# A sparse-attention search on one core: PSUM banks dealt out anew, three operations moved by a slot

**Trace summary.** One profiled execution on the slowest core, in us unless ns is written; L12 is line 12 of the kernel. 1 busy time (PEld: TensorE's weight loads), 2 busy tenths in 40 slices (PEclk: granted clock), 3 DMA queues, 4 the chain that ended last, 5 costly groups with the idle time before them and its releaser, 6 DMA issues. The chain is left out here.

```text
span 3379.8 us, 65802 instructions
## 1 busy us (share of the span) xinstructions
PE 2695.8 (80%) x16015; PEld 1056.6 (31%) x16015; DVE 2311.1 (68%) x4828; ACT 2148.2 (64%) x4878; POOL 1170.4 (35%) x2719
## 2 busy tenths in 40 slices
PE   6989888998636857888878878787887875888888
PEld 4555556775401211111111111111111241222234
DVE  3666653334646878778787787787876456888745
ACT  2555533333388868888878888887885244777710
POOL 0000000000057656676666766666666000000000
PEclk8999999998755566655555565655556687999988
DMA  3000000001700000000100000001000033111100
GB/s 91 2 2 2 3 2 1 1 0 62 248 18 28 23 23 21 28 21 25 30 21 25 25 26 26 21 25 30 21 25 18 6 114 108 39 37 38 31 1 25
DMA packets 130629, 109.33 MB, mean 32 GB/s; under 512 B 14792, under 2 KB 129640, under 8 KB 130224
## 3 DMA queue, kind: packets, MB, share of 16 engines
q1 hardware_dynamic: 130224, 105.30, 10.3%
HBM read 61.60 MB, written 42.47 MB: 31 GB/s over the span
## 5 line engine op out<-in xcount | busy, mean ns | idle before, releaser
L1414 ACT ACTIVATE se_junk<-se_score,se_nt 128x512 bf16<-128x512 f32 x1024 | 725.1, 711 | 77.9 <-POOL se_nt L1175 49.1
L1159 POOL TENSOR_TENSOR se_work<-se_side,se_score 128x512 f32<-128x512 bf16 x512 | 586.0, 1163 | 167.0 <-DVE se_ext L1472 158.4
L1550 DVE TENSOR_SCALAR se_drop<-se_g_p 128x512 bf16<-128x512 f32 x512 | 352.3, 688 | 202.4 <-PE se_g_p L1355 193.3
L1434 ACT ACTIVATE se_w<-se_h_p 128x512 f32<-128x512 f32 x512 | 300.8, 587 | 292.8 <-PE se_h_p L1365 292.4
L1465 DVE TENSOR_SCALAR_CACHE_REDUCE se_score<-se_cb 128x512 f32<-128x512 f32 x512 | 347.4, 681 | 132.6 <-PE se_cb L1333 118.9
L1355 PE MATMUL se_g_p<-se_stack_q,se_stack_k 54*128 54x512 bf16 x512 | 287.1, 561 | 169.7 <-DVE se_drop L1550 163.1
L1418 ACT ACTIVATE se_side<-se_score,se_level 128x512 bf16<-128x512 f32 x512 | 362.3, 712 | 3.5 <-POOL se_level L1181 2.9
L1875 DVE TENSOR_REDUCE dn_stat<-dn_s_p 128x2 f32<-128x1024 f32 x256 | 306.2, 1220 | 58.4 <-PE dn_s_p L1814 53.8
L1472 DVE MAX8 se_ext<-se_work 128x8 f32<-128x512 f32 x512 | 344.7, 685 | 0.5 <-issue 0.5
L1364 PE MATMUL se_h_p<-se_drop,se_neg_i 128*128 128x512 bf16 x512 | 289.6, 566 | 52.6 <-ACT se_w L1434 51.2
L1856 ACT ACTIVATE dn_e<-dn_h_p 128x512 f32<-128x512 f32 x512 | 277.0, 595 | 77.5 <-PE dn_h_p L1799 75.1
(11 more groups left out here) (347 smaller groups left out, 4751.9 us busy)
## 6 DMA issues: line engine op xcount, KB each, us to landing
se_stack_k<-parts SPq DMA_DIRECT2D x128, 96.0 KB, 2.8
parts<-ps_part SPq DMA_DIRECT2D x24, 384.0 KB, 3.1
parts<-ps_part SPq DMA_DIRECT2D x24, 256.0 KB, 2.3
se_score_q<-parts SPq DMA_DIRECT2D x64, 96.0 KB, 2.4
se_score_k<-parts SPq DMA_DIRECT2D x64, 96.0 KB, 2.4
se_stack_q<-parts SPq DMA_DIRECT2D x64, 96.0 KB, 2.7
parts<-pd_part SPq DMA_DIRECT2D x16, 384.0 KB, 3.2
dn_stack_q<-parts SPq DMA_DIRECT2D x64, 96.0 KB, 2.4
```

The source lines that it names most:

```text
L1159: pool.tensor_tensor(work[:, j % 8, :], side[:, j, :], score[:, (r - back) % 2, j, :], ALU.mult).then_inc(s_wk, 1)
L1414: act.activation(junk[:, n % 2, :], score[:, p, col, :], ACT.Sign, bias=nt[:, p, col:col + 1], accum_out=cs[:, p, rnd, col:col + 1]).then_ ...
L1434: act.activation(w[:, ch % 2, i, :], h_p[:, :], ACT.Exp).then_inc(s_exp, 1)
L1550: dve.tensor_scalar(drop[:, ch % 2, i, :], g_p[:, :], 0.0, None, ALU.is_lt).then_inc(s_mk, 1)
```

**Starting point.**

| what | value |
|---|---|
| median of 3 runs | 3389.81 us (3384.26 to 3395.99) |
| the profiled execution's own time, its span | 3381.57 us, 3379.8 us |
| 1600 to 2000 us, inside the search: PE, DVE, ACT, POOL busy | 321.96, 320.61, 329.33, 271.12 us of 400 |
| granted TensorE clock in that stretch | 0.57 |
| idle before `g_p` (L1355), most of it for `drop` | 169.7 us, 163.1 us |
| idle before the exponential (L1434), most of it for `h_p` | 292.8 us, 292.4 us |
| idle before `drop` (L1550), most of it for `g_p` | 202.4 us, 193.3 us |

**Computes.**

```python
k_keep = int(s * (1.0 - SPARSITY))            # 51 of 512
vals, idx = jax.lax.top_k(scores, k_keep)
sparse = zeros((n, s)).at[rows, idx].set(vals)
attn = softmax(sparse, axis=-1)               # a dropped key still weighs exp(0)
out = einsum('bhqk,bhkd->bhqd', attn, V)
```

**Modification.**

`db` goes from two banks to one, and `g_p` from one to two, so that the comparison of tile k waits for the mask of tile k-2 and no longer for that of k-1. All small uses share the one bank in the order flag, selected query, virtual scores, F1, F0, T. The selected query comes out in bf16. The virtual scores go from slot 12 to slot 13, ahead of that slot's `h_p`; VectorE copies them out after the threshold selection, not within it. F1 stays in slot 13, F0 goes to 14, T to 15, and VectorE's closing work is split accordingly. ScalarE's exponential stands at the head of the next slot, which puts it behind the pass on the virtual tile (`side_v`) and behind `floor`; in the other slots its place in the order is the same.

```diff
-MASK_AT, SCORE_AT, TALLY_AT = 10, 12, 14
+MASK_AT, SCORE_AT, TALLY_AT = 10, 13, 14
-        db = pb("db", [P, 2, S])
+        db = pb("db", [P, S])
-        g_p = pb("g_p", [P, S])
+        g_p = pb("g_p", [P, 2, S])
-        order = ["flag", "F0", "F1", "T"]
+        order = ["flag", "F1", "F0", "T"]
+            wait(pe, s_df, use(g, u))
+        later = lambda s: unit(s, LAG + 2)
...
-                            wait(pe, s_mk, TILES * (g - back) + k)
-                            pe.matmul(g_p[:, :], stack_k[...],
+                            wait(pe, s_mk, TILES * (g - back) + k - 1)
+                            pe.matmul(g_p[:, k % 2, :], stack_k[...],
+                        if s == SCORE_AT and counts(g):
+                            wait(pe, s_qf, g)
...
-                        if s == SCORE_AT and counts(g):
-                            wait(pe, s_qf, g)
...
-                        if s == 13 and ends(g):
-                            for k in range(2):
+                        if s in (13, 14) and ends(g):
+                            k = 14 - s
...
-                        if s == 14 and finals(g):
+                        if s == 15 and finals(g):
                             o = to(pe, g, "T").bitcast(BF16)
...
                     for s in range(SLOTS):
+                        back, k = later(s)
+                        if keys(g, back):
+                            ...
+                            act.activation(w[:, ch % 2, i, :], h_p[:, :], ACT.Exp).then_inc(s_exp, 1)
                         if s < EARLY:
...
-                        back, k = late(s)
-                        if keys(g, back):
-                            ...
-                            act.activation(w[:, ch % 2, i, :], h_p[:, :], ACT.Exp).then_inc(s_exp, 1)
                         if s == TALLY_AT and counts(g):
...
                         did(dve.tensor_reduce(thr[:, :], pick[:, 2, :, :], AX.X, ALU.add))
-                        keep_extra(g)
...
                         dve.tensor_tensor(pt[2], sr, pt[1], ALU.subtract).then_inc(s_sp, 1)
+                        keep_extra(g)
                     masks(g, 13)
                     if ends(g):
+                        dropped(g, r)
+                    masks(g, 14)
+                    if ends(g):
                         finish(g, r, batch)
-                    masks(g, 14)
                     masks(g, 15)
```

More of the change, by code:

```diff
@@ L996, in search_attention @@
         cb = pb("cb", [P, 2, S])
-        db = pb("db", [P, 2, S])
+        db = pb("db", [P, S])
         h_p = pb("h_p", [P, S])
-        g_p = pb("g_p", [P, S])
+        g_p = pb("g_p", [P, 2, S])
         u_p = [pb(f"u_p{i}", [P, S]) for i in range(2)]
-        (s_load, s_init, s_ld0, s_ld1, s_vld0, s_vld1, s_kl0, s_kl1, s_st0, s_st1, s_cu, s_cf0, s_cf1, s_cnt, s_big, s_nt, s_po, s_cfin, s_du, s_df0, s_df1, s_flag, s_fin, s_top,
+        (s_load, s_init, s_ld0, s_ld1, s_vld0, s_vld1, s_kl0, s_kl1, s_st0, s_st1, s_cu, s_cf0, s_cf1, s_cnt, s_big, s_nt, s_po, s_cfin, s_du, s_df, s_flag, s_fin, s_top,
          s_sel, s_sp, s_fl, s_hp, s_gp, s_exp, s_mk, s_pv, s_u, s_f, s_tok, s_pass, s_pass2, s_pass3, s_split2, s_wk, s_zero, s_sb, s_mu, s_qm, s_qf, s_vu, s_vcp, s_nv, s_vc, s_vk) = map(sem, (
-             "load", "init", "ld0", "ld1", "vld0", "vld1", "kl0", "kl1", "st0", "st1", "cu", "cf0", "cf1", "cnt", "big", "nt", "po", "cfin", "du", "df0", "df1", "flag", "fin", "top",
+             "load", "init", "ld0", "ld1", "vld0", "vld1", "kl0", "kl1", "st0", "st1", "cu", "cf0", "cf1", "cnt", "big", "nt", "po", "cfin", "du", "df", "flag", "fin", "top",
              "sel", "sp", "fl", "hp", "gp", "exp", "mk", "pv", "u", "f", "tok", "pass", "pass2", "pass3", "split", "wk", "zero", "sb", "mu", "qm", "qf", "vu", "vcp", "nv", "vc", "vk"))
         s_ld, s_kl, s_vld, s_st = (s_ld0, s_ld1), (s_kl0, s_kl1), (s_vld0, s_vld1), (s_st0, s_st1)
-        s_cf, s_df = (s_cf0, s_cf1), (s_df0, s_df1)
+        s_cf = (s_cf0, s_cf1)
         LD, KL = 4 * 16, 6 * 16
@@ L1026, in use @@
             return 4 + 4 * (g - 4) + n
[L1028 to L1033, removed]
         def to(pe, g, u):
-            before, k = half(g, u)
-            wait(pe, s_df[k], before)
-            return db[:, k, :]
+            wait(pe, s_df, use(g, u))
+            return db[:, :]
         def used(eng, g, u):
             wait(eng, s_du, use(g, u) + 1)
-            return db[:, half(g, u)[1], :]
-        def freed(g, u):
-            return s_df[half(g, u)[1]]
+            return db[:, :]
         def released(eng, g, u):
-            before, k = half(g, u)
-            wait(eng, s_df[k], before + 1)
+            wait(eng, s_df, use(g, u) + 1)
         scores = lambda g: not isinstance(g, int) or g < N
@@ L1353, in emit @@
                                 wait(pe, s_st[q], 64 * (alike(r, batch, 3) + 1))
-                            wait(pe, s_mk, TILES * (g - back) + k)
-                            pe.matmul(g_p[:, :], stack_k[rows_of(i, STAT), q, SIDE_MASK, i // 2, at],
+                            wait(pe, s_mk, TILES * (g - back) + k - 1)
+                            pe.matmul(g_p[:, k % 2, :], stack_k[rows_of(i, STAT), q, SIDE_MASK, i // 2, at],
                                       stack_q[rows_of(i, STAT), q, i // 2, :], start=True, stop=True).then_inc(s_gp, 1)
+                        if s == SCORE_AT and counts(g):
+                            wait(pe, s_qf, g)
+                            for pair in range(2):
+                                mm = pe.matmul(db[:, :], q_sel[0:HALF, pair, 0, :], score_k[0:HALF, (r - 1) % 2, pair, :],
+                                               start=(pair == 0), stop=(pair == 1))
+                            mm.then_inc(s_vu, 1)
                         back, k = late(s)
@@ L1370, in emit @@
                             wait(pe, s_sb, 2 * g)
+                            o = db[:, :].bitcast(BF16)
                             for pair in range(2):
                                 for t in range(TB):
-                                    mm = pe.matmul(db[0:HALF, pair, t * P:(t + 1) * P],
-                                                   sel_b[:, pair, t, :, :].rearrange("p h c -> p (h c)")[:, 0:HALF], m.ident_b[:, :],
-                                                   start=True, stop=True)
+                                    mm = pe.transpose(o[0:HALF, (TB * pair + t) * P:(TB * pair + t + 1) * P],
+                                                      sel_b[:, pair, t, :, :].rearrange("p h c -> p (h c)")[:, 0:HALF], m.ident_b[:, :])
                             mm.then_inc(s_mu, 1)
-                        if s == SCORE_AT and counts(g):
-                            wait(pe, s_qf, g)
[L1379 to L1382, removed]
                         if s == 13 and counts(g):
                             wait(pe, s_vcp, g)
-                        if s == 13 and ends(g):
-                            for k in range(2):
[L1387 to L1391, removed]
-                        if s == 14 and finals(g):
+                        if s in (13, 14) and ends(g):
+                            k = 14 - s
+                            o = to(pe, g, f"F{k}")
+                            wait(pe, s_u, 2 * (g - 3))
+                            for t in range(TB):
+                                mm = pe.transpose(o[:, t * P:(t + 1) * P], u_sb[:, k, t * P:(t + 1) * P], m.ident[:, :])
+                            mm.then_inc(s_du, 1)
+                        if s == 15 and finals(g):
                             o = to(pe, g, "T").bitcast(BF16)
@@ L1421, in emit @@
                     for s in range(SLOTS):
+                        back, k = later(s)
+                        if keys(g, back):
+                            ch, i = k // QUAD, k % QUAD
+                            wait(act, s_hp, TILES * (g - back) + k + 1)
+                            wait(act, s_pv, TB * (g - back) + ch - 1)
+                            act.activation(w[:, ch % 2, i, :], h_p[:, :], ACT.Exp).then_inc(s_exp, 1)
                         if s < EARLY:
@@ L1428, in emit @@
                                 tally(g, r % 2, PACE * (s - EARLY) + k)
-                        back, k = late(s)
-                        if keys(g, back):
-                            ch, i = k // QUAD, k % QUAD
-                            wait(act, s_hp, TILES * (g - back) + k + 1)
-                            wait(act, s_pv, TB * (g - back) + ch - 1)
-                            act.activation(w[:, ch % 2, i, :], h_p[:, :], ACT.Exp).then_inc(s_exp, 1)
                         if s == TALLY_AT and counts(g):
@@ L1533, in extra @@
                         wait(dve, s_mu, g)
-                        dve.tensor_tensor(q_sel[0:HALF, :, :, :].rearrange("p a t n -> p a (t n)"), db[0:HALF, :, :],
+                        dve.tensor_tensor(q_sel[0:HALF, :, :, :].rearrange("p a t n -> p a (t n)"),
+                                          db[0:HALF, :].bitcast(BF16).rearrange("p (a n) -> p a n", a=2),
```

(31 more changed lines are left out.)

**Predicted.** The prediction took the search to be bound by TensorE, VectorE and ScalarE waiting for one another, none full. Gains of 0.7 and 0.3 us in 32 groups make 32 us, 30 kept: 3360 us, between 3322 and 3392 us.

**Effect.** The kernel now needs 0.67% less time.

| | before | after |
|---|---|---|
| median | 3390.14 us (6 runs, 3384.26 to 3395.99) | 3368.61 us (6 runs, 3351.89 to 3374.21) |
| ratio, 95% interval | 1 | 0.9933 [0.9913, 0.9952] |
| the profiled execution, its span | 3381.57, 3379.8 us | 3351.89, 3350.1 us |

The kernel became 0.67% faster, 21.5 us by the medians, 0.67 us for each of 32 groups. The profiled execution of the changed kernel is the fastest of its six, so differences between the two traces overstate the gain.

A forecast was written before the change was run, and what follows sets the result against it.

The forecast's parts named there:

- largest term: At the flag in each group: ScalarE's new order less the single bank's price frees the flag 0.7 us earlier.
- The sum: Over the search's 32 groups: 0.7 and 0.3 us each, 32 us, of which 30 kept, giving 3360 us.
- The lower end that I named: Near 3322 us, if the 1.33 us wait before the virtual scores were gained too.
- The second threshold bank: TensorE's mask wait: only the comparison slips under it, since the exponent matmul needs the same mask; 0.3 us a group.
- ScalarE's order: The virtual tile's pass starts about 1.4 us earlier; GpSimd's failure count follows, for which TensorE waited 1.29 us at the flag.
- The single bank's price: F1 waits for the virtual scores' copy, exposing half of 1.97 us of transposes; the flag still comes 0.7 us earlier.
- TensorE's wait of 1.33 us for the selected query, before the virtual scores: It shrinks, but VectorE's selection holds up the next exponent anyhow, so nothing was counted for it.

**Why the forecast held, though its largest term did not.**

The outcome, outright: the kernel became 0.67% faster (21.5 us) because three parts gained about a third of a per cent each, and one part gave some 0.4% back. With the second threshold bank's earlier wait undone alone the kernel lost 0.41% of time against the changed one (14 us); with the exponential put back behind its slot's passes it lost 0.33% (11 us); with the selected query in f32 again, on top of the undone bank, 0.28% (9.5 us). With all three undone the rest of the change was 0.44% slower than the kernel before (15 us). The sum, 0.58%, meets the 0.67% within the uncertainty of such differences, about 0.25% each. This is a weaker test than it looks. With the bank and the query undone, the exponential's move was worth 0.42%, and with that figure the four lie on one chain of kernels and add up to the 0.67% by necessity; what is tested is that the exponential gives about the same in both places.

- **The sum.** I forecast 1.0 us a group, 30 us in all and 3360 us; measured were 0.67 us a group and 3368.61 us. Direction and size were right, in part by luck: a gain that I had not counted, 0.30 us from the bf16 query, stood in for a part of the 0.8 us that was missing from my largest term. The lower end that I named is a little off as well: 1.33 us more in each of 32 groups would end near 3317 us, not 3322.
- **The second threshold bank: right in mechanism, and in size as far as the runs can tell.** I said that the exponent matmul behind the comparison needs the same mask, so only the comparison itself slips under the wait, for 0.3 us a group. The trace shows just that: idle time before the comparison fell from 169.7 to 3.8 us, and before the exponent matmul it rose from 52.6 to 214.7 us. The run gave 0.43 us a group (14 us over 32), uncertain by 0.26 us. I had priced one of a group's waits; the kernel with the old wait had 87 of them in 28 groups.
- **ScalarE's order: right in mechanism.** I said that the move of the exponential changes the order only around the pass on the virtual tile, which need not wait behind a stalled exponential any more, and that TensorE's wait for GpSimd's failure count, ahead of the flag sum, shrinks with it. With the exponential put back, the flag waited 60.8 us in 28 groups for that count against 36.8 us for count and bank together in the changed kernel, 0.86 us a group. Only 0.35 us a group of it (11 us) reached the end.
- **The single bank's price: the step that failed.** I let the flag come earlier by more than the single bank costs, with half of the 1.97 us of F1's and F0's transposes (those of the result) in the open, and kept 0.7 us a group. Measured, the exponential's gain of 0.35 us and the rest's loss of 0.47 us (15 us over 32) make about -0.1 us, and the flag's own wait shrank by 0.2 us a group, from 42.3 to 36.8 us in 28 groups. F1, which now shares the bank with the virtual scores, stood 67.1 us in 26 waits, 2.6 us each, until VectorE had copied these out behind its threshold selection. With the virtual scores put back in slot 12 and their copy back inside the selection, everything still in one bank, this wait was gone and the kernel was 0.42% faster than the changed one (3352.73 us), nearly the whole loss. So the loss goes with the move of the virtual scores and their copy and not, as far as the runs can tell, with the single bank as such: what is left for that, 0.02%, is uncertain by 0.3%. Slot and copy were put back together, so how much is due to either stays open.
- **TensorE's wait of 1.33 us for the selected query, before the virtual scores: counted as nothing, and not shown by itself.** When that wait came back whole (39.8 us in 28 groups), the kernel still became faster; but F1's 67.1 us went at the same time, so only the exchange of the two is measured.
- **Not in the sum at all: the selected query in bf16.** I read the diff's bf16 as a way to fit one bank. VectorE's multiplication fell from 1215 to 680 ns, 0.53 us a group; in the group of the kernel before that I had read, VectorE shows no idle time from the mask ahead of it at 1813.75 us to the mask behind the selection at 1824.88 us. The bf16 brought 0.28% in the changed kernel with the old wait and 0.19% [0.04, 0.34] alone in the kernel before, 6 to 9.5 us of the 17 us that it saves in busy time. The Trainium skill, "VectorE: DVE Perf Modes", section "Why PSUM operands drop a tier", says that an operand in PSUM caps VectorE at its doubled 16-bit mode, and at single rate for f32. The trace agrees: 1024 elements took 680 ns with all operands in bf16 and 1215 ns with one in f32.

So about 0.43 + 0.30 us of bank and bf16 carry the 0.67 us, and the order of the passes about pays for the virtual scores' later slot, all within these uncertainties. One rival stays open. The granted TensorE clock, averaged over an execution, was 0.742 of full speed in 35 executions of the kernel before and 0.746 in the six of the changed one, whose execution at 0.753 took 3351.89 us and whose execution at 0.742 took 3374.21 us. No run separates how much of a difference came by the clock.

**What to carry to other kernels.**

Look at every operation whose type or bank changes by the way, and price it by its rate: a cast that was made to fit a bank brought an operation on the path from 1215 to 680 ns. In a loop where all engines wait for one another, do not price a saved wait in full: here 0.86 us a group of a shorter wait on TensorE brought 0.35 us, and 17 us of saved VectorE time brought 6 to 9.5 us. Price apart every part that a change bundles: here one part cost 0.44% while the whole gained 0.67%. When several small uses share one buffer, see which engine frees it and what that engine does just before: the copy behind VectorE's selection held up F1, which had nothing to do with it.

**What the runs showed of the hardware that was not expected.**

A VectorE cast of 128x32 elements took between 195 and 1211 ns in the kernel before (median 1093) and as a rule 197 ns in the changed one (median; largest 1096). In the slow case VectorE's and GpSimd's timelines of the kernel before run in step:

```profile
1821.20 1.21 DVE L1619 CAST se_stat_part<-se_stat 128x32 bf16<-128x32 f32 x1
1822.44 1.08 DVE L1621 TENSOR_TENSOR se_stat_rest<-se_stat,se_stat_part 128x32 f32<-128x32 f32 x1
1823.56 1.09 DVE L1623 CAST se_stat_part<-se_stat_rest 128x32 bf16<-128x32 f32 x1
```

```profile
1821.19 3.40 POOL L1159 TENSOR_TENSOR se_work<-se_side,se_score 128x512 f32<-128x512 bf16 x3
```

Three multiplications of GpSimd, 1.17 us each, start 0.01 us before the first of three small operations, and each of these lasts about as long as one of them. The Trainium skill, "SBUF — State Buffer", section "🔬 SBUF: two separate sides", says that VectorE and GpSimd share a pair of ports, which one instruction holds until it ends, so that the other engine's blocks; of VectorE's operations this holds for those in a mode that uses two ports and those with two inputs in SBUF. These rows fit that for the subtraction, which has two such inputs; the casts' mode stands in no view, and no run here took GpSimd's multiplications away.

In the changed kernel the copy of the virtual scores no longer stands in the selection, and in one group of its trace the first three small operations end before GpSimd begins. The slow one is then the fourth, right ahead of the copy for which F1 waits:

```profile
1851.47 1.21 DVE L1615 TENSOR_TENSOR se_stat_part<-se_stat_rest,se_stat_part 128x32 bf16<-128x32 f32 x1
1852.58 0.68 DVE L1532 COPY se_score_v<-se_db 128x512 f32<-128x512 f32 x1
```

```profile
1851.45 3.40 POOL L1148 TENSOR_TENSOR se_work<-se_side,se_score 128x512 f32<-128x512 bf16 x3
```

The quick first cast goes with the copy's place rather than with the bf16 query. With the bf16 query alone its median stayed at 1097 ns, and with the bank, the query and the exponential undone it was 197 ns; only with the bank and the query undone and the exponential left in its new place was it long again, 981 ns, which stays unexplained. Nor does it decide the time: in the fastest kernel, with the virtual scores back in slot 12, the median was 1096 ns.
